# The first head pair of an attention batch walks its query blocks upwards, with two table pieces loaded earlier

## What was changed

In each batch's first head pair the blocks go upwards, 0 to 3 (order `UP`); the other seven keep `DOWN`. The first two units wait only for the score banks to be free, and each block waits for its own keys, values and transposed queries; the last tile's keys are turned after the second unit's scores. Table pieces 0 and 1 of that head pair are loaded at the end of the projections, as soon as the last `x` is transposed; pieces 2 and 3 follow behind the last query transpose. The ring begins at place 4 in every head pair (`FIRST`), and the seventh unit of a batch, the first on place 0, waits for the last turning of keys. On DVE and ACT the first two head pairs are now written out and the loop runs over six; on POOL the first is written out and the loop runs over seven.

```diff
+FIRST = 4
+class Order:
+    def __init__(self, blocks, first_null):
+        self.blocks = tuple(blocks)
+        self.units = [(i, j) for i in self.blocks for j in range(4 * i + 4)]
...
+UP = Order(range(NB), 6)
+DOWN = Order(reversed(range(NB)), 4 * NB - 3)
 # SP
+                def first_table(i):
+                    sp.wait_ge(tab_ld, 16 * (b * HP * NB + i) + 16)
+                    alone(sp)
+                    sp.dma_start(tab[:, :, 512 * i:512 * i + 512],
+                                 bass.AP(table.tensor, 1 + P + 512 * i, [[1, P], [TABW, 2], [1, 512]])).then_inc(tab_ld, 16)
+                def first_tables(t, u):
+                    if t != NT - 1:
+                        return
+                    sp.wait_ge(table_stored, 16)
+                    for u in range(2):
+                        sp.wait_ge(b_xd[u], 16 * (NT // 2) * (b + 1))
+                    sp.wait_ge(c_xb, NT * b + 2)
+                    first_table(0)
+                    first_table(1)
...
                     for n in range(3):
                         sp.wait_ge(b_proj[n], NT * (b + 1))
-                    with sp.Fori(0, HP) as hp:
-                        for i in BLOCKS:
...
+                    first_table(2)
+                    first_table(3)
+                    for i in DOWN.blocks:
+                        table_piece(1, i, UP.units.index((NB - 1, 4 * (NB - 1 - i) + 3)))
+                    with sp.Fori(2, HP) as hp:
+                        for i in DOWN.blocks:
+                            table_piece(hp, i, DOWN.units.index((i, 4 * i + 3)))
-                return [(load_x, 0), (turn_q, 6), (turn_x, 1)], attend, [(turn_y, 4), (reload_x, 3), (turn_o, 0)]
+                return [(load_x, 0), (turn_q, 6), (turn_x, 1), (first_tables, 3)], attend, [(turn_y, 4), (reload_x, 3), (turn_o, 0)]
 # POOL
                     pool.wait_ge(b_pn, b + 1)
                     alone(pool)
-                    with pool.Fori(0, HP) as hp:
-                        for k in POOL_LOW:
-                            low_part(hp, k)
+                    pool.wait_ge(b_lo, NT * (b + 1))
+                    for k in UP.pool_low:
+                        low_part(0, UP, k)
+                    with pool.Fori(1, HP) as hp:
+                        for k in DOWN.pool_low:
+                            low_part(hp, DOWN, k)
 # ACT, null_part
+                    if order is UP and turn == 0:
+                        act.wait_ge(b_pn, b + 1)
+                        for u in range(2):
+                            act.wait_ge(b_qd[u], 16 * (NT // 2) * (b + 1))
 # ACT and DVE, attend
-                    heads(0, True)
-                    with act.Fori(1, HP) as hp:
-                        heads(hp, False)
+                    heads(0, UP, None)
+                    heads(1, DOWN, UP)
+                    with act.Fori(2, HP) as hp:
+                        heads(hp, DOWN, DOWN)
 # DVE, bias
-                    if i == BLOCKS[0] and j in NEARER:
-                        dve.wait_ge(tab_ld, 16 * ((b * HP + hp) * NB + NEARER.index(j) + 1) + 16)
+                    if order is UP and j == 0:
+                        dve.wait_ge(tab_ld, 16 * (before + i + 1) + 16)
+                    elif order is DOWN and i == NB - 1 and j in NEARER:
+                        dve.wait_ge(tab_ld, 16 * (before + NEARER.index(j) + 1) + 16)
+                    if order is UP and FIRST + k == RING:
+                        dve.wait_ge(b_turned, NT * (b + 1) + 2)
 # PE
+                def b_turn_keys(t, u):
+                    if t < NT - 1:
+                        b_turn_k(t, u)
-                project = [(b_project(2), 3), (b_project(1), 3), (b_turn_v, 4), (b_project(0), 3), (b_turn_k, 5)]
+                project = [(b_project(2), 3), (b_project(1), 3), (b_turn_v, 4), (b_project(0), 3), (b_turn_keys, 5)]
+                def ready(k):
+                    i, j, c0 = UP.unit(k)
+                    if k < 2:
+                        pe.wait_ge(b_qn, NT * (b + 1) + 1 + k)
+                    if j == 0:
+                        pe.wait_ge(b_cd, NT * b + 4 * i + 4 + 1)
+                        pe.wait_ge(b_vl, NT * b + 4 * i + 4 + 1)
+                        for u in range(2):
+                            pe.wait_ge(b_qd[u], 16 * (NT // 2 * b + 2 * i + 2))
+                    if k == 0:
+                        pe.wait_ge(ones_set, b + 1)
+                        pe.wait_ge(b_vw, 2 * len(WHOLE_KEYS) * (b + 1))
...
                 def attend():
-                    pe.wait_ge(b_cd, NT * (b + 1) + 1)
-                    pe.wait_ge(b_vl, NT * (b + 1) + 1)
-                    pe.wait_ge(ones_set, b + 1)
-                    pe.wait_ge(b_vw, 2 * len(WHOLE_KEYS) * (b + 1))
-                    pe.wait_ge(b_pn, b + 1)
-                    for u in range(2):
-                        pe.wait_ge(b_qd[u], 16 * (NT // 2) * (b + 1))
                     for hp in range(HP):
+                        order, behind = ((UP, None), (DOWN, UP), (DOWN, DOWN))[min(hp, 2)]
                         for k in range(NU):
-                            score(hp, k)
-                            weigh_slot(hp, k)
+                            score(hp, order, k)
+                            if hp == 0 and k == 1:
+                                b_turn_k(NT - 1, (NT - 1) % 2)
+                            weigh_slot(hp, order, behind, k)
```

More of the change, by code:

```diff
@@ L61 @@
 HP = H // 2
-BLOCKS = tuple(reversed(range(NB)))
-UNITS = [(i, j) for i in BLOCKS for j in range(4 * i + 4)]
-NU = len(UNITS)
+NU = sum(4 * i + 4 for i in range(NB))
 RING = 10
@@ L84 @@
 WHOLE_KEYS = (3,)
-WHOLE = tuple(k for k, (i, j) in enumerate(UNITS) if j in WHOLE_KEYS and j < 4 * i)
-POOL_LOW = tuple(k for k in range(NU) if k not in WHOLE)
 SUMS = 3
@@ L92, with unit, turn, bank @@
 LATE = (0, 0, 1)
[L93 to L109, removed]
+class Order:
+    def __init__(self, blocks, first_null):
+        self.blocks = tuple(blocks)
+        self.units = [(i, j) for i in self.blocks for j in range(4 * i + 4)]
+        at = self.units.index
+        self.whole = tuple(k for k, (i, j) in enumerate(self.units) if j in WHOLE_KEYS and j < 4 * i)
+        self.pool_low = tuple(k for k in range(NU) if k not in self.whole)
+        self.nulls = {at((i, 4 * i + 1)): i for i in self.blocks[1:]}
+        self.nulls[first_null] = self.blocks[0]
+        self.drains = {at((i, 4 * i + 1 + q)) + LAG + LATE[q] + 1: (i, q) for i in self.blocks for q in range(3)}
+        self.stores = {at((i, 4 * i + 3)) + LAG + LATE[2] + 2: i for i in self.blocks}
+    def unit(self, k):
+        i, j = self.units[k]
+        return i, j, P * max(0, j - 4 * i)
+    def turn(self, i):
+        return self.blocks.index(i)
+    def bank(self, i, q):
+        return 4 + (SUMS * self.turn(i) + q) % 4
+UP = Order(range(NB), 6)
+DOWN = Order(reversed(range(NB)), 4 * NB - 3)
 def since(eng, semaphore, count):
@@ L420, in attend, with table_piece @@
+                def table_piece(hp, i, last):
+                    sp.wait_ge(biased, (b * HP + hp - 1) * NU + last + 1 + CB)
+                    sp.wait_ge(tab_ld, 16 * ((b * HP + hp) * NB + DOWN.turn(i)) + 16)
+                    alone(sp)
+                    src = bass.AP(table.tensor, hp * (2 * TABW) + 1 + P + 512 * i, [[1, P], [TABW, 2], [1, 512]])
+                    sp.dma_start(tab[:, :, 512 * i:512 * i + 512], src).then_inc(tab_ld, 16)
                 def attend():
-                    sp.wait_ge(table_stored, 16)
@@ L565, in batch, with low_part @@
                 project = [(b_xlow, 1), (b_low, 5), (b_power, 0), (b_klow, 4)]
-                def low_part(hp, k):
+                def low_part(hp, order, k):
                     n = (b * HP + hp) * NU + k
-                    i, j, c0 = unit(k)
-                    r = k % RING
+                    i, j, c0 = order.unit(k)
+                    r = (FIRST + k) % RING
                     pool.wait_ge(expd, n + 1)
@@ L740, in batch, with exps, null_part, store_o @@
                            (b_high, 4), (b_rootof, 3), (b_khigh, 4)]
-                def exps(hp, k):
+                def exps(hp, order, k):
                     n = (b * HP + hp) * NU + k
-                    i, j, c0 = unit(k)
+                    i, j, c0 = order.unit(k)
+                    r = (FIRST + k) % RING
                     act.wait_ge(biased, n + 1 + CB)
[L746 to L750, removed]
+                    act.activation(probs[:, r, :, c0:512], probs[:, r, :, c0:512], ACT.Exp).then_inc(expd, 1)
+                def null_part(hp, order, i):
+                    turn = order.turn(i)
+                    m = (b * HP + hp) * NB + turn
                     act.wait_ge(o_added, 3 * m + 3)
+                    if order is UP and turn == 0:
+                        act.wait_ge(b_pn, b + 1)
+                        for u in range(2):
+                            act.wait_ge(b_qd[u], 16 * (NT // 2) * (b + 1))
                     for t in range(8):
```

(116 more changed lines are left out.)

8 lines of the change are left out of this document (1 added, 7 removed).

## The computation

```python
xn = ln(x, g_norm)
q = (xn @ Wq).reshape(b, n, 16, 64).transpose(0, 2, 1, 3)
k, v = split(xn @ Wkv)                       # one head of 64, shared
k, v = concat([null_k, k]), concat([null_v, v])
sim = einsum('bhid,bjd->bhij', l2norm(q) * q_scale, l2norm(k) * k_scale) * 8
sim = sim + rel_pos_bias                     # by head and i - j
attn = softmax(where(causal, -big, sim))
y = ln(einsum('bhij,bjd->bhid', attn, v) @ Wout, g_out)
return x + ternary_ffn(y)                    # quantised rows times {-1, 0, 1}
```

## Where the time went without the edit

| | before |
|---|---|
| time, median of 3 runs | 1587.95 us |
| profiled execution: time / span | 1586.78 / 1585.0 us |
| granted TensorE clock, mean | 0.972 |
| PE / DVE / ACT / POOL busy, share of the span | 91% / 76% / 66% / 80% |
| POOL low parts (L574), 592 units: busy / idle before them | 935.0 / 53.2 us |
| bias additions (L1055), 640 units: busy / idle before them | 668.9 / 206.7 us |
| loads of table pieces (L433), 64: issue to landing | 4.6 us |

### Profiler output for the unedited kernel

The page is one execution under the profiler, slowest core; times in us unless marked ns, Lnnn a source line. Parts: engine busy times, 40 slices in busy tenths (PEclk is TensorE's granted clock), DMA queues, the critical chain, the costliest instruction groups (busy, mean ns, idle before and its releaser), DMA issues.

```text
span 1585.0 us, 39540 instructions
## 1 busy us (share of the span) xinstructions
PE 1439.8 (91%) x13844; PEld 933.9 (59%) x13844; DVE 1201.3 (76%) x2071; ACT 1045.3 (66%) x2140; POOL 1265.3 (80%) x908
## 2 busy tenths in 40 slices
PE   4888986999999999997998995999999999998896
PEld 2444543776776766765443552776776776776342
DVE  4455885788788788784997885788788788787697
ACT  4664654888888888887111554788888888888210
POOL 4564655999999999997563663999999999999553
PEclk9999996999999999998999997999999999999898
DMA  7003963201201111101885885111111111110686
GB/s 210 1 1 81 171 140 80 52 18 41 48 21 41 41 28 41 41 15 28 165 194 140 165 162 106 28 42 41 28 41 41 28 41 41 28 28 1 140 188 151
DMA packets 225620, 114.93 MB, mean 73 GB/s; under 512 B 193200, under 2 KB 193712, under 8 KB 225456
## 3 DMA queue, kind: packets, MB, share of 16 engines
q1 hardware_dynamic: 220864, 104.42, 31.0%
q10 hardware_dynamic: 4608, 8.39, 1.5%
HBM read 58.11 MB, written 8.54 MB: 42 GB/s over the span
## 4 chain that ended last, share of the span: by engine, by line
PE 55%; issue 14%; DVE 11%; POOL 7%; DMA 2%; ACT 2%; DVEq 1%; SPq 1%; ACTq 0%; POOLq 0%
PE ps L1319 16%; PE ps L1283 11%; PE ps L1252 11%; PE ps L1286 11%; DVE work L1055 6%; PE ps L1305 5%; POOL work L587 4%; DVE work L1074 2%; POOL work L604 2%; DMA tab<-bias_table 1%; ACT qo L762 1%; DMA tab<-in_x 1%; PE ps L1189 0%; SPq L449 0%; ACT work L753 0%
## 5 line engine op out<-in xcount | busy, mean ns | idle before, releaser
L574 POOL TENSOR_TENSOR work<-work 128x1024 f16<-128x1024 f32 (+3 forms) x592 | 935.0, 1622 | 53.2 <-ACT work L746 52.6
L1055 DVE SCALAR_TENSOR_TENSOR work<-ps,tab 128x1024 f32<-128x1024 f32 (+3 forms) x640 | 668.9, 1057 | 206.7 <-PE ps L1286 172.5
L746 ACT ACTIVATE work<-work 128x1024 f32<-128x1024 f32 (+3 forms) x640 | 577.3, 923 | 181.3 <-DVE work L1055 175.2
L1319 PEld LDWEIGHTS ps<-vals,work 128*128 128x128 bf16 (+1 forms) x7936 | 429.8, 98 | 112.4 <-POOL work L574 4.2
L1319 PE MATMUL ps<-vals,work 128*128 128x129 f16 (+1 forms) x7936 | 451.2, 207 | 2.8 <-POOL work L574 2.7
L1283 PE MATMUL ps<-qo,kT 128*128 128x512 f16 (+3 forms) x1280 | 345.6, 352 | 52.8 <-DVE work L1055 36.3
L1286 PE MATMUL ps<-qo,kT 128*128 128x512 f16 (+3 forms) x1280 | 344.0, 351 | 0.0
L1286 PEld LDWEIGHTS ps<-qo,kT 128*128 128x128 f16 x1280 | 123.5, 99 | 119.0 <-issue 6.0
L1359 PE MATMUL ps<-wout,work 128*128 128x512 f16 x768 | 175.4, 387 | 15.7 <-DMA work<-work 15.7
L1252 PE MATMUL ps<-wq,tab 128*128 128x512 f16 x768 | 176.4, 380 | 0.5
L1359 PEld LDWEIGHTS ps<-wout,work 128*128 128x128 f16 x768 | 76.4, 100 | 110.1 <-DMA work<-work 15.9
(11 more groups left out here) (135 smaller groups left out, 1300.6 us busy)
## 6 DMA issues: line engine op xcount, KB each, us to landing
tab<-bias_table SPq DMA_DIRECT2D x64, 512.0 KB, 4.6
tab<-in_x SPq DMA_DIRECT2D x64, 256.0 KB, 3.1
out_x<-work ACTq DMA_DIRECT2D x32, 256.0 KB, 2.1
work<-in_L_cond_Wq SPq DMA_DIRECT2D x1, 2048.0 KB, 9.0
work<-in_L_cond_Wout SPq DMA_DIRECT2D x2, 1024.0 KB, 10.4
qo<-in_L_cond_w SPq DMA_DIRECT2D x1, 1024.0 KB, 7.4
work<-work SPq DMA_TRANSPOSE x64, 4.3
qo<-in_L_cond_b SPq DMA_DIRECT2D x2, 256.0 KB, 5.5
```

Of the source, the lines that this page charges most:

```text
L574: pool.tensor_tensor(low[:, k % LRING, :, c0:512], probs[:, r, :, c0:512], high[:, r, :, c0:512], ALU.subtract).then_inc(low_pool, 1)
L746: act.activation(probs[:, k % RING, :, c0:512], probs[:, k % RING, :, c0:512], ACT.Exp).then_inc(expd, 1)
L1055: dve.scalar_tensor_tensor(out=probs[:, k % RING, :, c0:512], in0=ps[:, 2 * (k % 2):2 * (k % 2) + 2, c0:512], scalar=SCORE, in1=tab[:, :, ...
L1319: last = pe.matmul(ps[:, sum_bank(i, q), (t % SUMS) * VS:(t % SUMS) * VS + w], parts[:, rings[part], e, s * P:(s + 1) * P], vals[:, j, 0:w ...
```

## Timing with the edit

New time over old: 0.9843, so faster.

The changed kernel takes 1563.46 us (median of 4 runs, 1561.6 to 1565.56) against 1588.42 us (4 runs): a ratio of 0.9843, 95% interval 0.9826 to 0.986, 25 us less. The profiled execution has a span of 1559.4 us, against 1585.0.

The account below looks back on a forecast made before the run. Waits at the seam between projections and attention, holding up POOL, were taken as the bound: 8.8 + 3.9 = 12.7 us a batch, less 1 to 2, about 11.5; 2 x 11.5 = 23, 1588 - 23 = 1565 us, range 1558 to 1574.

Parts of the forecast that it names:

- That the seam holds up POOL: Between a batch's projections and its attention nothing is saturated; a chain of waits holds up POOL, with TensorE close behind.
- That POOL starts at 245.0 us: First batch's seam: after the null scores' exponential at 243.9 us, POOL begins at about 245.0 instead of 253.8, 8.8 us earlier.
- That early loads might hold up the query transposes: Slower case: table transfers sharing the transposes' queue, and drains, cost some 15 us a batch; about 1593 us, slower given 0.03.
- That 12.7 us a batch is the most, less 1 to 2 us for the slow clock and block 0's drains: Gain per batch at the seam: at most 12.7 us, after 1 to 2 us taken off about 11.5 us.
- the start: Term for POOL's first unit at each batch's seam: it begins 8.8 us earlier.
- the pauses behind it: Term for POOL's later pauses of 2.76 and 1.17 us at the seam: they close, saving 3.9 us.
- The 1 to 2 us taken off: Deduction per batch from the 12.7 us, for the slow TensorE clock and block 0's early drains.
- The clock as a rival cause: Rival at the seam: TensorE's low clock carries the gain, 5 us a batch or more when kept high; no chance given.

## Afterwards

### Why the prediction came out

The main cause: POOL, which sets the pace of attention, starts some 8 us earlier in each batch, counted from its last piece of projection, and pauses less behind the start, because two waits that ran side by side, for the bias table and for the transposed queries, were both taken away. Its idle time before the low parts fell by 24.5 us (53.2 to 28.7), the kernel's time by 25.0 (1588.4 to 1563.5). Neither wait alone was worth much: with the table pieces loaded late again the kernel took 1585.8 us, with the first scores late again 1582.0, with both 1586.6. So the upward order and the ring's start alone bring 1.9 us (1588.5 in the same comparison).

**That the seam holds up POOL** was right, and the runs show it well. In the seven kernels of this study POOL's idle time before its low parts was 53.2, 28.7, 52.5, 49.1, 53.4, 50.8 and 32.4 us (before, changed, table late, scores late, both late, clock kept up, ring at place 0). The time of the traced execution less this idle time lies between 1531.8 and 1535.3 us in all of them. The profile of the kernel before gives PE 91% and POOL 80% of the span; that POOL decides is read from the stretch, where in the changed kernel it runs 47 units without a gap. The Trainium skill (Perfetto Trace Analysis, Identifying the Most-Contended Engine) says that the busy share of matmuls is not a good measure of how near TensorE is to its limit; this case agrees in so far as PE's 91% does not make it the limit: the time follows POOL's gaps.

**That POOL starts at 245.0 us**, behind the exponential of the null scores, came out at 244.79, with the path as forecast: what stays there is the last tile's chain, the ScalarE table load and the null scores. That the number fits so closely is partly luck. The chain itself is some 0.5 us longer than before, as the last turning of keys now stands behind the second unit's scores (it starts 1.02 us after POOL's piece of the last keys, 240.16 to 241.18, instead of 0.48, 240.86 to 241.34), but POOL's last piece of projection came 0.7 us sooner (240.54, not 241.24), for a reason that no run shows. Counted from that piece, POOL starts 8.3 us earlier in the first batch and 7.8 in the second, not 8.8.

**That early loads might hold up the query transposes** came only in part and cost nothing: the two transposes behind the loads took 6.4 and 5.9 us to land instead of 4.2 to 4.3, but the last one was issued 0.03 us after POOL's last piece of projection and landed 4.3 us later, before and after.

**That 12.7 us a batch is the most, less 1 to 2 us for the slow clock and block 0's drains**, gave 11.5 us a batch; measured were 13.2 and 11.8. That the sum came within 2 us a batch is partly luck, as its terms were off both ways: the start gave the 8.3 and 7.8 us above, the pauses behind it, summed over the batch, 4.9 and 3.4 instead of 3.9. The 1 to 2 us taken off had no row behind them. In the first batch the rows show no cost of the slow clock to POOL beyond, at most, the 0.5 us above: the first score starts 9.7 us earlier, TensorE's work is denser (4.51 us of 5 from 238 to 243), and its clock is up by 243 us, not 263. In the second batch it was up by 958 us but fell once more, to 0.66 in the stretch from 964 to 969. These are stretches of PE in the changed kernel (from:to, length, busy us and count, granted clock, DMA share, GB/s):

```profile
238.00:243.00 5.00, 4.51 (x20) 0.66 0.57 108
243.00:248.00 5.00, 4.31 (x29) 1.00 0.86 159
248.00:253.00 5.00, 2.69 (x33) 1.00 0.51 115
...
964.00:969.00 5.00, 4.51 (x44) 0.66 0.23 57
```

In the kernel before, the stretches from 238 to 258 us stand at 0.50 and the one to 263 at 0.54. And the pauses later in the first head pair moved differently in the two batches. The kernel before had 0.43, 0.97 and 0.87 us at the end of the first batch's first head pair and the start of the second; in their place the changed one has 0.74 and 0.18 in its third and fourth blocks. That puts the first batch over the 12.7. In the second batch it has 2.5 us of pauses there, against 2.3 before at the pair's end. That the fallen clock made these 1.6 us more than in the first batch fits the rows, but no run shows it.

**What the prediction did not see** is what the drains (DVE reading out a block's sums) cost when POOL has no stock of finished exponentials. It counted the start (8.8 us) and the pauses right behind it (3.9 us), and the drains of block 0 as a small extra. With the table pieces late again, POOL started 8.9 us later in the first batch, but the whole cost there was 13.7 us, most of the rest in pauses: the first drain waits 1.77 us for ACT's null part, the bias additions behind it wait too, and POOL, with no exponentials left, stops 2.25 us and then five more times. So the upward order has pauses of its own, 5.5 and 4.1 us in the two batches of that kernel (the downward one has 2.3 at the pair's end), and most of them are hidden only where the early bias additions let ACT take seven exponentials in a row. The waits run side by side, and with either of them the pauses come back: that is why the two waits are worth 23.2 us together and 0.8 and 4.7 us one at a time.

**The clock as a rival cause:** with idle TensorE kept busy at the seam of the kernel before, the clock stayed up from 226 us on and the time fell by 3.2 us; POOL's first wait stayed at 10.5 us. So the clock is a small part. That in the changed kernel it is up sooner because the scores come earlier is read from the rows; no run held it low there.

**The ring's start** was left out of the sum. With the ring begun at place 0, POOL starts at the same 244.78 us, and the kernel took 1566.9 us: some 3.4 us that the four places bring, near the noise. In the trace the bias additions come 1.5 us later, so the stock is smaller, and POOL stops 1.57 us at the first batch's first drain, where the changed kernel runs on. The downward order with both waits taken away was not tried; that it could not start as early, since block 3 needs the last queries and the table's piece that lies over the projections' memory, is argued from the code.

### What to carry to other kernels

At a seam between stages, list everything the first unit waits for and when each arrives: waits that run side by side must all be taken away, and taking away one shows little (0.8 or 4.7 us of 23.2 here). Choose the order of the first pass so that its first units need what is ready first. And give the engine that sets the pace a stock before the first stall: the same drain that stopped POOL for 2.25 us with an empty stock cost nothing there with seven exponentials ahead.

### What the runs showed of the hardware

In the changed kernel's first scores, at 239.25 us, a pair of matmuls of 512 columns took 0.85 us on the chain of waits, at the lower of TensorE's two clock levels (1.2 GHz); at 255.64 us it took 0.43, at the upper. The stretch from 238 to 243 us has a granted clock of 0.66, with 4.51 us of work, and the next 1.00. In the kernel before it was busy 3.88 us between 248 and 253 and only 2.22 between 253 and 258, with gaps at the table waits, and the clock rose only in the stretch that ends at 263. I had expected the earlier start to run longer at the low clock.

A gap at the first drain did not always bring the clock down. In the first batch of the changed kernel TensorE did nothing from 251 to 253 us, and the granted clock stayed at 1.00. In the second batch it did 0.09 us of work from 962 to 963, none to 964 and 0.51 to 965, and the granted clock of the next three microseconds was 0.52, 0.50 and 0.50, though TensorE was busy throughout them.

A table piece of 512 KB and the query transposes shared the DMA engines in 232 to 238 us with a DMA share of 0.86 instead of 0.46. The transposes issued at 231.97 and 237.24 us took 6.4 and 5.9 us to land instead of 4.2 to 4.3; the last one, issued at 242.70, took 4.3.
